# Three weight pieces in flight and four value slots in the context stage of a decoder layer

### What is the reference?

```python
# cross-attention
k = (cond @ wk.T + bk).reshape(B, L, H, D).transpose(0, 2, 1, 3)
v = (cond @ wv.T + bv).reshape(B, L, H, D).transpose(0, 2, 1, 3)
...
# FFN
def weight_quant(w):
    wf = w.astype(jnp.float32)
    s = 1.0 / jnp.clip(jnp.mean(jnp.abs(wf)), EPS, None)
    return (jnp.clip(jnp.round(wf * s), -1.0, 1.0) / s).astype(w.dtype)
...
x = x + _L0_attn_ref(_layernorm(x, axis=-1), ...)
x = x + _L0_xattn_ref(_layernorm(x, axis=-1), ctx_2048, ...)
x = x + _L0_ffn_ref(_layernorm(x, axis=-1), ...)
```

### What does the change do?

The spare row pairs that hold FFN pieces in flight go from six to three; with them the wait of GpSimd's queue for a summed piece becomes one for the piece three back. The value slots, and the semaphores that count their stores, go from two to four.

```diff
-        vst = k.sb("value_out", [P, 2, 512], F32, c)
+        vst = k.sb("value_out", [P, 4, 512], F32, c)
...
-        s_v = [k.sem(f"values_stored{i}") for i in range(2)]
+        s_v = [k.sem(f"values_stored{i}") for i in range(4)]
...
-        SPARE = 6
+        SPARE, VOUT = 3, 4
...
                     sp.dma_start(vd[b, :, lb].rearrange("q p c -> p q c"),
-                                 vst[:, a % 2, :].rearrange("p (q c) -> p q c", c=P)).then_inc(s_v[a % 2], 16)
+                                 vst[:, a % VOUT, :].rearrange("p (q c) -> p q c", c=P)).then_inc(s_v[a % VOUT], 16)
...
                 sp.wait_ge(s_k[i], len(key_turns) // 2 * 2 * 16)
-                sp.wait_ge(s_v[i], LT // 2 * 16)
+            for i in range(VOUT):
+                sp.wait_ge(s_v[i], LT // VOUT * 16)
...
-                    if a >= 2:
-                        dve.wait_ge(s_v[a % 2], a // 2 * 16)
-                    nc.vector.tensor_tensor(vst[:, a % 2, :], src, bv[:, :], ALU.add).then_inc(s_free, 1)
+                    if a >= VOUT:
+                        dve.wait_ge(s_v[a % VOUT], a // VOUT * 16)
+                    nc.vector.tensor_tensor(vst[:, a % VOUT, :], src, bv[:, :], ALU.add).then_inc(s_free, 1)
```

### Where does the old version spend its time?

How to read it: one execution, slowest core, us unless ns; L and a number is a source line. 1 busy time by engine, 2 the same in 40 slices (tenths; PEclk the granted TensorE clock), 3 DMA queues, 4 the chain that set the end, 5 groups by cost and what they waited for, 6 DMA issues and landing times. The chain is left out here.

```text
span 1074.6 us, 17019 instructions
## 1 busy us (share of the span) xinstructions
PE 921.0 (86%) x5602; PEld 678.6 (63%) x5614; DVE 742.5 (69%) x1646; ACT 571.4 (53%) x1156; POOL 283.5 (26%) x190
## 2 busy tenths in 40 slices
PE   6987886898998999899984599999999996429958
PEld 5865764786887888788773256666666664214434
DVE  3421762786768677776856778888888885976765
ACT  3346331564446455454622377888888784137751
POOL 0112000000000000000000057898889850306700
PEclk9998898998999999999997779999999999659979
DMA  5899522002001100100005698867877511900001
GB/s 181 276 356 369 165 65 98 20 2 69 21 1 43 35 10 0 59 29 0 10 1 113 225 261 214 206 159 212 219 192 171 144 39 33 213 37 3 0 10 69
DMA packets 94356, 116.35 MB, mean 108 GB/s; under 512 B 32673, under 2 KB 61985, under 8 KB 94177
## 3 DMA queue, kind: packets, MB, share of 16 engines
q1 hardware_dynamic: 85360, 83.98, 28.9%
q0 software_dynamic: 8944, 31.73, 8.9%
HBM read 83.18 MB, written 26.21 MB: 102 GB/s over the span
## 5 line engine op out<-in xcount | busy, mean ns | idle before, releaser
L1440 DVE CUSTOM_DVE_ANT_0 xprobs<-xscore,mask_half 128x1024 f32<-128x1024 f32 x128 | 155.2, 1215 | 9.6 <-PE xscore L1339 5.6
L1398 ACT ACTIVATE xprobs<-xprobs,xneg_max 128x1024 f32<-128x1024 f32 x128 | 146.2, 1143 | 4.9 <-DVE xneg_max L1440 4.7
L1304 POOL DMA_DIRECT2D ffn_weight_rows<-in_wg x8 | 5.8, 726 | 514.5 <-POOLq L1041 514.4
L1352 PE MATMUL xtrans<-identity,xprobs 128*128 128x128 f32 x1024 | 135.8, 276 | 3.8 <-ACT xprobs L1398 2.0
L1352 PEld LDWEIGHTS xtrans<-identity,xprobs 128*128 128x128 f32 x1024 | 118.7, 141 | 26.5 <-ACT xprobs L1398 8.7
L808 ACT ACTIVATE probsT_hi<-trans_bank 128x128 fp32r<-128x128 f32 (+3 forms) x128 | 55.3, 432 | 135.4 <-PE trans_bank L726 76.3
L1451 DVE COPY xprobsT<-xtrans 128x512 f32<-128x512 f32 x128 | 88.5, 691 | 45.0 <-issue 22.2
L1339 PE MATMUL xscore<-packed_k,packed_q 128*128 128x512 f32 x256 | 98.2, 468 | 11.9 <-PEq L1041 8.9
L1409 ACT ACTIVATE xprobsT<-xtrans 128x512 f32<-128x512 f32 x128 | 76.4, 597 | 58.3 <-PE xtrans L1352 56.9
L798 ACT ACTIVATE probs<-probs,neg_max 128x512 f32<-128x512 f32 (+3 forms) x128 | 71.8, 561 | 44.0 <-DVE neg_max L895 41.2
L1310 POOL TENSOR_SCALAR ffn_weight_rows<-ffn_weight_rows 128x1024 f32<-128x1024 f32 x24 | 87.4, 3643 | 2.2
(11 more groups left out here) (217 smaller groups left out, 2153.4 us busy)
## 6 DMA issues: line engine op xcount, KB each, us to landing
packed_k<-keys_split SPq DMA_DIRECT2D x32, 512.0 KB, 13.4
packed_q<-queries_split SPq DMA_DIRECT2D x32, 256.0 KB, 5.7
keys_split<-key_hi SPq DMA_DIRECT2D x16, 256.0 KB, 4.8
keys_split<-key_lo SPq DMA_DIRECT2D x16, 256.0 KB, 5.8
ctx_rows<-in_wg POOLq DMA_DIRECT2D x8, 512.0 KB, 8.6
ctx_rows<-in_wu POOLq DMA_DIRECT2D x8, 512.0 KB, 7.2
values_scratch<-value_out SPq DMA_DIRECT2D x16, 256.0 KB, 2.3
ctx_rows<-in_wd POOLq DMA_DIRECT2D x8, 512.0 KB, 7.5
```

The costliest lines, as they stand in the source:

```text
L1352: last = nc.tensor.transpose(p_t[hp][:, h2, t * P:t * P + P], S[u % 2][:, (2 * hp + h2) * HT + t, lb * P:lb * P + P], k.ident[:, :])
L1398: nc.scalar.activation(sl, sl, ACT.Exp, bias=nmax[:, u % 2, i:i + 1], scale=-1.0, accum_out=den[:, u % 2, i:i + 1]).then_inc(s["exp"], 1)
L1440: nc.vector.tensor_tensor_reduce(S[u % 2][:, i, :], p_s[i % 2][:, :], mask[UNITS[u][1]][:, i % HT, :], -1.0, BIG, ALU.add, ALU.min, nmax[: ...
```

### How fast was the old version?

| | before |
|---|---|
| time, median of 3 | 1076.98 us |
| profiled execution: time, span | 1076.53 us, 1074.6 us |
| TensorE (PE) busy | 921.0 us, 86% |
| VectorE (DVE) busy | 742.5 us, 69% |
| ScalarE (ACT) busy | 571.4 us, 53% |
| GpSimd (POOL) busy | 283.5 us, 26% |
| 80 to 90 us: PE busy, PE clock, DMA | 10.00 us, 1.00, 329 GB/s |
| 90 to 104 us: PE busy, PE clock, DMA | 6.60 us, 0.87, 403 GB/s |
| 104 to 126 us: PE busy, PE clock, DMA | 20.77 us, 0.93, 196 GB/s |

### What did the forecast say?

TensorE should bound the context stage, but transfers hold it up: 7.6, 1.5 and 1 to 2 us make about 10.5 us, less 1 us given back, reaching the end nearly whole: 1067.5 us, from 1063.5 to 1073.5.

### Faster or slower?

The kernel now needs 0.65% more time.

The change makes the kernel slower: 1084.91 us median (1082.12 to 1086.53) against 1076.98 us, a ratio of 1.0065 with a 95% interval of 1.0051 to 1.0079.

What follows compares the result with a forecast made beforehand.

Steps and rivals of the forecast that it cites:

- The sign: Whole kernel: faster, 1067.5 us, with a chance of 0.82 for faster by over 0.3%.
- 7.6 us stop in the value turns: Context stage, values: four slots evict values 2 and 3 without waiting, so TensorE's whole 7.6 us stop goes.
- slow matmuls behind it: Context stage, behind TensorE's stop: about seven matmuls at 0.63 us against 0.39 us, an estimated 1.5 us gained.
- before the last keys: Context stage, last key turns: key stores get a larger transfer share; 1 to 2 of TensorE's 4.1 us go.
- the second step that failed: Context stage, layer norm: twentieth sum near 103 to 108 us, square root after it; six banks cover VectorE's wait.
- The size of the slots' gain: Context stage: about 10.5 us less TensorE time, 1 us given back for value stores that must still land.
- The strongest other side: Context stage: pieces every 3.2 us or slower, square root after 116 us, 1079 us; chance of slower 0.06.

### Why was the prediction wrong?

- **The sign.** The prediction was faster, 1067.5 us, by 9.5 us; measured is 1084.91 against 1076.98 us. It took the stages behind the context stage, which computes the cross-attention's keys and values, to begin earlier and run as before. That step failed in the self-attention, which each engine runs as a loop over head groups. The change removes two wait instructions from VectorE's stream, so that the attention loop, which nobody edited, stands two instructions earlier in it. VectorE then waits 4.36 and 4.41 us at the start of the loop's second and third pass, while 11 packets of instructions are fetched between 300 and 500 us in place of 2. This is the main cause of the slowdown: with two idle waits put back on VectorE the changed kernel took 1077.86 us (ratio to before 1.0015, 0.9993 to 1.0038), and with two instructions taken out of VectorE in the kernel before, and nothing else of the change, that kernel took 1084.88 us (1.0067, 1.0047 to 1.0087).
- **The gain in the context stage.** The prediction let TensorE lose its 7.6 us stop in the value turns, about 1.5 us of slow matmuls behind it, and 1 to 2 us before the last keys. The keys gave more than that (4.1 to 0.8 us). The stop at the values didn't go; it moved. The prediction saw that VectorE would wait for the layer norm's square root, which ScalarE takes only after it has summed the twentieth FFN weight piece, and held that TensorE's six PSUM banks would cover that wait. This is the second step that failed. Pieces came every 2.4 us, not every 2, the twentieth was summed from 112.23 us on, and the square root ran at 114.69 us, not soon after a twentieth sum between 103 and 108. VectorE waited 13.6 us for it with the ninth value just emptied; TensorE filled its banks and stood still for 7.4 us until 116.73 us. The stage was left at 128.45 us, 0.76 us earlier than before.
- **Each half on its own.** Three pieces in flight alone, with two slots, took 1080.6 us, 4.0 us more than before, with the square root at 118.02 us. Four slots with six pieces, and VectorE's instruction count kept, took 1073.49 us, 3.1 us less, at an interval of the ratio (0.995 to 1.0014) that still holds 1, so this gain isn't shown. By the medians the halves about cancel: both together, with the count put back, come to +1.3 us. The change's total is close to their sum with the 8.3 us that two instructions fewer cost alone: 4.0 - 3.1 + 8.3 = 9.2 us, against 7.9 measured.
- **The size of the slots' gain.** A gain of about 10 us in the stage was too much even without the delayed square root: with six pieces in flight and four slots the fifth and sixth value still waited 6.74 and 9.45 us for the first two stores to land, and the stage ended 4.0 us earlier. The term was taken from TensorE's stops; the stores set the limit.
- **What was named as the way to lose.** The strongest other side was pieces that come only every 3.2 us or slower, so that the square root falls after 116 us, for 1079 us in all. Its condition wasn't met: pieces came every 2.4 us. Yet the root fell nearly as late, at 114.69 us, since twelve pieces at that pace from 83.85 us on already lead to 112.23 us; and the kernel took 1077.86 us once the loop's waits were taken away. That its 1079 us comes so near is in part luck.
- **Left open.** Between the stage's end and 201 us the changed kernel gained some 3 us more, -0.76 to -3.99 us at one reciprocal of the softmax (205.32 against 201.33 us). About 1.5 us of it lie in VectorE's wait on "issue" just before that reciprocal, 2.62 us before and 1.13 us after. With two instructions taken out of VectorE in the kernel before it was 1.13 us too, and with two put back into the changed kernel 2.68 us; but four slots with six pieces, and the count kept, had 1.12 us, so the count alone doesn't set it. TensorE's granted clock was 0.76 in 126 to 140 us against 0.68; no run isolates what that is worth. The balance above is of whole kernels, so the loop's 8.3 us are what is left after such a gain.

### What carries over to other kernels?

When an engine runs a loop, count what a change adds to or takes from that engine's instructions anywhere ahead of it, waits included: two instructions moved this kernel by 8.3 us, more than either half of the intended change. After such a change look at the first instruction of each pass for a wait on "issue" and at the packets of the instruction queue in the loop's stretch; if they rose, try to pad the stream with waits that are already met before judging the change itself. And where one engine does two jobs in a fixed order (here sums of a stream of pieces, then a square root that others need), fewer pieces in flight delay the second job as well.

### What did the runs show of the hardware?

- The same loop, with the same instructions, starts its later passes with or without a reload of instructions, depending on where it stands in the stream. With the reload VectorE stood still for 4.14 to 4.41 us at each of the two returns (four such waits in two kernels), and 11 packets of 8 KB (0.27 MB in 34 packets over the whole changed kernel) were fetched between 300 and 500 us in place of 2. In the changed kernel the loop's branch is recorded at 327.17 and 426.54 us, and three packets start behind each, the first at 328.20 and 427.55 us, where the waits begin. The Trainium skill, page "Runtime: NRT & Kernel Launch", section "Instruction fetch mechanics", says that a taken branch whose target lies outside the two pages at hand makes the engine fetch the target page by DMA before it can go on; the trace agrees, by those waits of 4.4 us and the nine added packets. The same section gives blocks of 16 KiB; the packets here had 8 KB, and no run shows whether two of them make a block.
- Two instructions fewer in VectorE's stream switch the reload on, in the changed kernel (1084.91 us, and 1077.86 us with two put back) and in the kernel before (1076.58 us, and 1084.88 us with two taken out) alike. Whether one would do, and how far the loop could move the other way before the reload comes back, was not tried.
- Stores of 256 KB can land late while loads of 512 KB are queued: the median from issue to landing was 2.3 us over all the value stores before, but one took 19.9 us with up to six pieces queued (the view of the value tile).

```profile
DMA to landing us min/median/max: 2.3/2.3/19.9
```

With three pieces in flight and nothing else changed the longest was 9.7 us, but the median rose to 5.3 us, and VectorE's waits for value stores fell only from 24.1 to 21.1 us. With four slots the longest was 19.5 us with six pieces and 10.1 us with three.
